# The last units of the second attention written out: order of scores, pieces for maxima and residual

**Trace summary.** How to read it: one execution, slowest core, us unless ns; L and a number is a source line. 1 busy time by engine, 2 the same in 40 slices (tenths; PEclk the granted TensorE clock), 3 DMA queues, 4 the chain that set the end, 5 groups by cost and what they waited for, 6 DMA issues and landing times. The chain is left out here.

```text
span 143.7 us, 2667 instructions; the slowest of 8 cores (143.3 to 143.7 us)
## 1 busy us (share of the span) xinstructions
PE 131.6 (92%) x911; PEld 80.6 (56%) x911; DVE 107.8 (75%) x290; ACT 94.0 (65%) x223; POOL 55.7 (39%) x105
## 2 busy tenths in 40 slices
PE   6989999999999999899899977989998899999990
PEld 2255667776667555365465664766766556454440
DVE  3789969776866737889699979889997603885992
ACT  7256298868886864472667777869785896364640
POOL 7324046478643780502019764045270250250000
PEclk9999999999999999999999999999999999999999
DMA  4660000000000000000000000000000000000011
GB/s 61 166 210 0 0 5 0 2 0 9 0 0 0 0 5 0 0 0 5 0 0 0 2 0 0 5 0 0 2 5 0 0 0 5 0 0 0 2 36 37
DMA packets 1821, 1.99 MB, mean 14 GB/s; under 512 B 144, under 2 KB 1424, under 8 KB 1808
## 3 DMA queue, kind: packets, MB, share of 16 engines
q1 hardware_dynamic: 1808, 1.83, 4.9%
HBM read 1.57 MB, written 0.26 MB: 13 GB/s over the span
## 5 line engine op out<-in xcount | busy, mean ns | idle before, releaser
L603 DVE TENSOR_REDUCE mw<-ps 128x2 f32<-128x512 f32 (+1 forms) x56 | 36.4, 688 | 8.3 <-PE ps L398 5.4
L528 ACT ACTIVATE probs<-ps 128x384 f32<-128x384 f32 (+1 forms) x64 | 33.1, 543 | 10.9 <-PE ps L427 6.3
L682 POOL TENSOR_TENSOR km<-qk,const_in 96x512 fp32r<-96x512 f32 (+1 forms) x14 | 17.5, 1250 | 32.2 <-DVE qk L584 21.9
L231 PE MATMUL ps<-zeros_h 128*128 128x512 bf16 x86 | 27.6, 420 | 1.4 <-POOL zeros_h L159 1.4
L394 PE MATMUL ps<-km,qk 96*128 96x512 f32 x56 | 23.1, 446 | 0.5 <-POOL km L682 0.2
L446 PE MATMUL ps<-probs,vx 128*32 128x256 f32 (+1 forms) x256 | 15.4, 358 | 0.0
L265 POOL TENSOR_TENSOR rstd<-veps,minus_half 128x2 f32<-128x2 f32 x8 | 5.7, 713 | 24.4 <-DVE veps L260 24.3
L427 PE MATMUL ps<-qk,km 128*128 128x256 f32 x64 | 12.7, 302 | 0.7 <-ACT probs L528 0.7
L691 POOL TENSOR_SCALAR_AFFINE_SELECT probs<-probs 128x256 f32<-128x256 f32 x30 | 11.5, 409 | 4.5 <-ACT probs L528 4.5
L231 PEld LDWEIGHTS ps<-zeros_h 128*128 128x128 bf16 x86 | 7.8, 106 | 9.0 <-issue 4.9
L394 PEld LDWEIGHTS ps<-km,qk 96*128 96x128 f32 x56 | 10.3, 189 | 3.7 <-issue 2.1
(11 more groups left out here) (160 smaller groups left out, 254.1 us busy)
## 6 DMA issues: line engine op xcount, KB each, us to landing
wf_in<-weights_f SPq DMA_DIRECT2D x1, 436.0 KB, 6.6
wb_in<-weights_b SPq DMA_DIRECT2D x1, 389.0 KB, 7.0
X<-x_in SPq DMA_DIRECT2D x2, 128.0 KB, 4.2
wa_in<-weights_a SPq DMA_DIRECT2D x1, 256.0 KB, 4.9
y_out<-X SPq DMA_DIRECT2D x2, 128.0 KB, 1.9
causal_in<-causal SPq DMA_DIRECT2D x1, 128.0 KB, 5.7
const_in<-const SPq DMA_DIRECT2D x1, 66.5 KB, 3.9
```

What stands on the lines that cost most here:

```text
L231: nc.tensor.matmul(S["ps"][0:rows, bank, :], S["zeros_h"][:, 0:rows], S["zeros_h"][:], start=True, stop=True)
L528: act.activation(probs[:, u % 2, i, 0:cols], ST[i % 2][:, 0:cols], ACT.Exp, scale=scale).then_inc(S["ex"], 1)
L603: dve.reduce_max(mw[:, u % 2, t, :].rearrange("p (i e) -> p i e", e=DH)[:, heads, 0], MX[n % 3][:, 0:cols].rearrange("p (i k) -> p i k", k ...
L682: pool.tensor_tensor(km[0:SL, g, 0:n, :], qk[0:SL, g, 1, :].bitcast(F32).unsqueeze(1).broadcast_to([SL, n, T]), S["const"]["head_rows"][0: ...
```

**Starting point.**

| what | value |
|---|---|
| measured, median of 3 | 145.57 us (145.48 to 145.61) |
| the profiled execution's own time | 145.43 us |
| its span, slowest core | 143.7 us (all cores 143.3 to 143.7) |
| TensorE (PE) busy | 131.6 us, 92% |
| VectorE (DVE) busy | 107.8 us, 75% |
| ScalarE (ACT) busy | 94.0 us, 65% |
| GpSimd (POOL) busy | 55.7 us, 39% |
| granted TensorE clock in 102 to 143.7 us | 1.00 |
| TensorE busy in 105.80 to 108.80 us | 2.64 of 3.00 us |
| TensorE busy in 108.80 to 112.10 us | 2.87 of 3.30 us |
| TensorE busy in 112.10 to 114.20 us | 2.08 of 2.10 us |
| TensorE busy in 114.20 to 118.17 us | 3.74 of 3.97 us |

**Computes.**

```python
x = x + attn_a(layernorm(x))       # 16 heads of 8, causal
x = x + ffn(layernorm(x))
x = x + attn_b(layernorm(x))       # below
x = x + ffn(layernorm(x))

def attn_b(x):                     # layer norm with gamma and beta, then
    q, k, v = split(x_n @ W_qkv + b_qkv)             # 16 heads of 8
    scores = einsum('bhqd,bhkd->bhqk', q, k) * SCALE
    scores = scores - max(scores, axis=-1, keepdims=True)
    attn = exp(scores)
    attn = attn / maximum(sum(attn, axis=-1, keepdims=True), 1e-12)
    ctx = einsum('bhqk,bhkd->bhqd', attn, v)
    return ctx @ W_proj + b_proj

def ffn(x):                        # three cycles, each with the same small network
    for _ in range(3):             # gelu layers 128 -> 128 -> 64 -> 32 -> 1, sigmoid
        out = out + coupling(out, global_gate) * twist(out)
```

**Modification.** TensorE's units 5, 6 and 7 of the second attention were `unit(1, 5)` and `last_units(1)`; they are now one written list. VectorE's residual addition of unit 5 moves behind the spread, and ScalarE's copy of the turned y moves behind the fourth exponential. No instruction is added or left out.

```diff
+        def last_units_b():
+            B = NB + 1
+            att.scores(B, 1, 0)
+            att.scores(B, 1, 1)
+            att.turn_o(NB)
+            att.scores(B, 1, 2)
+            att.turn_max(B, 2)
+            att.scores(B, 1, 3)
+            att.scores_for_max(B, 3, 0)
+            att.scores_for_max(B, 3, 1)
+            att.turn_y(NB)
+            att.times_v(B, 0)
+            att.scores(B, 2, 0)
+            att.scores_for_max(B, 3, 2)
+            att.scores_for_max(B, 3, 3)
+            att.scores(B, 2, 1)
+            att.project(NB)
+            att.scores(B, 2, 2)
+            att.scores(B, 2, 3)
+            att.turn_max(B, 3)
+            att.times_v(B, 1)
+            for i in range(HG):
+                att.scores(B, 3, i)
+            ffs[1].turn(0)
+            att.times_v(B, 2)
@@ TensorE
-        for u in range(4, UNITS - 2):
-            unit(1, u)
-        last_units(1)
+        unit(1, 4)
+        last_units_b()
         last_feed_forward()
@@ ScalarE, unit
-            if b == 1 and g == 1:
-                att.copy_yT_act(B - 1)
             if p == 0 and u == 1:
                 high_parts(*at_end)
             att.exponentials(B, g, 3)
+            if b == 1 and g == 1:
+                att.copy_yT_act(B - 1)
@@ VectorE, unit
-            elif p == 0 and u == 5:
+            elif u == 5:
                 maxima(*n2)
                 att.add_residual(B - 1)
-            elif u == 5:
-                for j in range(att.piece_count(B) - 1):
-                    att.maxima(*n2, j)
-                att.add_residual(B - 1)
-                att.maxima(*n2, att.piece_count(B) - 1)
-                att.spread_maxima(*n2)
```

**Effect.** Run time stayed within half a per cent, down by 0.48%.

| what | before | after |
|---|---|---|
| measured, medians of one comparison | 145.61 us | 144.89 us (144.8 to 145.19) |
| ratio of the medians of the two, 95% interval | | 0.9952 (0.9936 to 0.9969) |
| the profiled execution's own time | 145.43 us | 144.80 us |
| its span, slowest core | 143.7 us | 143.1 us |
| TensorE records found in the stretch, busy | 11.29 of 12.33 us | 11.17 of 11.59 us |

What follows compares the result with a forecast made beforehand. TensorE was taken to bound the kernel from unit 5 of the second pass to the feed-forward; its gaps shrink from 1.04 to about 0.55 us, a gain near 0.45 us, giving 145.1 us, range 144.8 to 145.6 us.

Steps and rivals of the forecast that it cites:

- That TensorE bounds the stretch, and the gain is kept behind it: Unit 5 to feed-forward: TensorE busy nearly throughout, only its gaps can be won; order unchanged from the last product on.
- That the wait before the turn of y goes: Unit 5: TensorE's 0.36 us gap goes, filled by the fourth head's scores and two pieces.
- That the wait at unit 6's third head goes: Unit 6: TensorE's 0.45 us gap goes, with pieces, second head and projection between first and third head.
- That VectorE's last spread would come just in time: VectorE, before unit 7's maxima are turned: the last spread ends just as TensorE wants it, near 112.1 us.
- That the turn of the normalised rows gives part back: Unit 7: the 0.39 us turn moves behind the fourth head, so waits for exponentials stay open, 0.55 us against 0.23 us.
- gain near 0.45 us: Whole change: TensorE's gaps shrink from 1.04 to about 0.55 us, a gain near 0.45 us.
- some 0.8 us earlier: Unit 7's first scores start some 0.8 us earlier, near 113.4 us.
- waits of 0.55 us instead of 0.23: TensorE's waits for unit 7's exponentials: estimated at 0.55 us in all, against 0.23 us before.
- The way to the other side: Later pieces hold VectorE, unit 7's maxima arrive late, TensorE waits, time ends at 145.9 us; chance of slower 0.13.

Runs made afterwards that it cites:

- The two halves of the change: Against the kernel before: TensorE's unit 5 alone in the new order, 145.07 us; units 6 and 7 alone, with the residual moved, 145.08 us.

**Why the prediction was right, and which of its sizes was off.**

**The main cause.** In units 5 to 7 the kernel before was bound by TensorE from the turn of y on, and its program order made it wait three times (0.36, 0.45 and 0.23 us). In the first two waits later work of its own was ready, and the new order puts that work there; the third wait, for unit 7's first exponential, stays and is now 0.39 us. From unit 5's first scores to the feed-forward's first layer the slowest core took 12.33 us before and 11.59 us after, and the 25.5 us behind it did not change. Three moves carry this together. Two pieces and the projection stand between unit 6's heads: with unit 5 alone reordered and all else as before, the stretch took 12.14 us and the wait of 0.45 us was still there. The fourth head's scores of unit 5 now stand ahead of the turn of y: put back behind it (together with ScalarE's copy of y, which by itself changed the stretch by 0.02 us), the stretch took 12.01 instead of 11.55 us. And the residual stands behind the last spread of the maxima: put back alone, the stretch took 12.25 us and the kernel was no longer measurably faster than before (ratio 0.9994, 0.9982 to 1.0006).

**That TensorE bounds the stretch, and the gain is kept behind it**: right from the turn of y on. Up to there the chain of waits of the kernel before ran over VectorE, whose y came 2.49 us into the stretch before and after the change. After the change the chain lies on TensorE from unit 4 to unit 7.

**That the wait before the turn of y goes**: right in direction, worth less by itself than the 0.36 us of its record. With unit 5 alone reordered the stretch was 0.20 us shorter. The turn of y started when VectorE had y, 2.55 us into the stretch; after the change it starts at 2.65 us, because TensorE comes to it only then. Won are the fourth head's scores (0.34 us from start to start), which now stand before it; lost are 0.04 us by which the product behind the turn starts later and 0.10 us by which the piece behind the product takes longer. The prediction filled this wait with the fourth head and two pieces. The pieces have no part in it: with them put back ahead of the third head the stretch took 11.55 us. In their new place they leave TensorE waiting for the spread of unit 6's maxima instead, a wait of 0.22 us in the row of the weight load.

**That the wait at unit 6's third head goes**: right. The first head's bank is free for the third 1.10 us after the first head started, and the two heads that TensorE had for that time are 0.65 us. With two pieces and the projection in between it has 1.41 us of work, and ScalarE is no longer waited for.

**That VectorE's last spread would come just in time**: right. It ended at 112.25 us, 6.26 us into the stretch, and TensorE turned the maxima at 112.30 us. That there is no slack was shown by putting the residual back: the spread ended 0.65 us later in the stretch and TensorE waited 0.60 us.

**That the turn of the normalised rows gives part back**: right in sign. It used to fill a wait for unit 7's first exponential and now stands behind the fourth head of unit 7. The normalised rows were ready at 114.99 us, ahead of the turn at 115.41 us, as predicted. The prediction did not say why the turn has to stand there: put back between the heads, TensorE waited 0.87 us for the normalised rows, which the later residual delays, and the stretch took 11.92 us.

**The term that was mis-sized** is the prediction's "gain near 0.45 us": it was 0.74 us (its own waits, 1.04 less 0.55 us, give 0.49 us). Two numbers stand behind it, both too careful. Unit 7's first scores were to start "some 0.8 us earlier"; within the stretch they start 8.36 us in before (114.20 less 105.84 us) and 7.39 us after (113.38 less 105.99 us), 0.97 us earlier. And the way from there to the first layer was to grow by 0.32 us (waits of 0.55 us instead of 0.23); it grew from 3.97 to 4.20 us, by 0.23 us: the wait that stays is 0.39 us at one place, 0.16 us more than the one before, and the other 0.07 us are longer steps from start to start. 0.97 less 0.23 is 0.74. The 0.17 us by which the first number was short are not in the idle time that TensorE's matmul rows record (0.81 us up to unit 7). They are in the steps from start to start of the same work in another order: the turn of unit 7's maxima with the product of unit 5 took 1.08 instead of 1.22 us, the last two pieces together 0.47 instead of 0.56 us, the turn of y 0.31 instead of 0.37 us. Against that the turn of o, the first two pieces, the third and fourth head and the turn of unit 6's maxima took 2.03 instead of 1.91 us. Why a step is shorter in one order than in another no run shows.

The Trainium skill, in "Perfetto Trace Analysis", section "Per-instruction lifecycle: what the profiler-reported window actually captures", says that the end of a TensorE record is computed from the instruction's size and not observed. The traces here fit that: the wait for the spread of unit 6's maxima stands in no matmul row; the idle time summed from such ends fell by 0.62 us (from 12.33 - 11.29 to 11.59 - 11.17 us) while the starts show 0.74 us, and with unit 5 alone it fell by 0.35 us (from 12.34 - 11.31 to 12.14 - 11.46 us) where the starts show 0.20 us.

**The way to the other side**, maxima of unit 7 coming late because the pieces stand later and hold VectorE, did not occur. VectorE did begin its reductions later (108.60 us, 2.61 us into the stretch, against 2.41 us before), but with the two pieces put back ahead of the scores the stretch took 11.55 us, nearly the same as 11.59 us.

**What to carry to other kernels.**

When an engine that is busy nine tenths of the time still waits, look for work in its own later program that is already ready, and move it ahead of the waiting instruction; the waits say roughly what can be won (here 0.81 us of waits removed and 0.97 us won up to unit 7), but read it from the starts of the instructions, not from the sum of idle times. A loop over two banks takes its time whatever stands in it, as long as that is short enough (here scores, exponential, scores: 1.10 us in unit 6 with two heads in it and a wait of 0.45 us), and work that does not touch the two banks is filler for it. After such a move look at the other engines' lists too: what they did in the old waits (here one addition of 0.43 us on VectorE) may now stand ahead of what is awaited, and without moving it the gain is gone.

**What the runs showed that was not expected.**

The two halves of the change gave 0.20 and 0.33 us alone and 0.76 us together (core 0). The piece that was missing is one head's scores. With unit 5's fourth head left behind the product and all else changed, ScalarE idles 1.05 us, then has two exponentials at once, and unit 6's second head waits for the first of them. Held against the kernel with the fourth head ahead of the turn of y (the two kernels whose stretches are 12.01 and 11.55 us), the late head costs 0.24 us up to unit 6's pieces (two heads take 0.58 us from start to start, one takes 0.34 us). Then unit 6's second head starts another 0.14 us later and takes 0.10 us longer (0.34 instead of 0.24 us). Together that is 0.48 us, against the 0.46 us measured. The last two terms, 0.24 us, arise only where unit 6's second head follows so soon, as it does with the other half of the change; they account for the 0.23 us by which the two halves together give more than their sum.
